# A graph network with its rounds written out and 112 instead of 96 edge tiles counted on TensorE

## What was changed

112 tiles are counted, the first 96 of them as before and 16 new ones with four nodes each, in two batches of eight; each pass gathers for 42 rounds instead of 43. A batch takes 15 slots instead of 20: 8 that count, 6 that sum, 1 for the product; its additions are spread over the next 8 slots. On TensorE, VectorE and ScalarE the rounds of a pass are written out instead of looped over (GpSimd's loop stays). A node step is spread over 3 ticks in the first pass and 10 in the second, one tick per slot, where it had 4 slots; the last step takes three blocks of nodes. The accumulators are zeroed in the steps by VectorE, where GpSimd did it after the second pass.

```diff
-HEAD_BODIES = 6
+HEAD_BODIES = 7
-PHASES = ((3, 12, 4, HEAD_TILES // 2), (2, 16, 3, 0))
-BATCH_ROUNDS = 5
-BATCH_SLOTS = BATCH_ROUNDS * BODY
-BUILD_SLOTS = 11
-SUM_SLOTS = 7
+PHASES = ((4, 8, 2, 96), (3, 12, 4, 48), (2, 16, 3, 0))
+BATCH_SLOTS = 15
+BUILD_SLOTS = 8
+SUM_SLOTS = 6
+ADD_SLOTS = 8
+LAST_ADD_SLOTS = 4
...
+LAST = PAIRS - 2
+STAGES = LAST + 1
+LAST_BLOCKS = NODE_STS - LAST * PAIR
...
+            def due(slot):
+                for q in range(STAGES):
+                    tick = slot - ((FIRST_STAGE + q) * BODY + 1)
+                    if 0 <= tick < ticks:
+                        stages(tick, q, pair_of(q), FIRST_STAGE + q, PAIR if q < LAST else LAST_BLOCKS,
+                               SWAP < q < LAST)
...
-                for width, batch, count, tile in PHASES:
-                    with e.Fori(0, count) as m:
-                        for rr in range(BATCH_ROUNDS):
-                            i = m * BATCH_ROUNDS + (begin + rr)
...
-                with e.Fori(FIRST_STAGE + SWAP + 1, ROUNDS) as i:
-                    slots(i, True, (i - FIRST_STAGE, i - FIRST_STAGE, i))
+                end = ROUNDS * BODY
+                for i in range(ROUNDS):
+                    at = body(i, True)
+                    for s in range(BODY):
+                        at(s)
+                        if head is not None:
+                            head(i * BODY + s)
+                        due(i * BODY + s)
+                for slot in range(end, end + 2):
+                    due(slot)
                 after(ROUNDS, True)
-                with e.Fori(ROUNDS - FIRST_STAGE, PAIRS) as q:
-                    for s in range(BODY):
-                        stages(s, q, q)
+                for slot in range(end + 2, end + 2 + ticks):
+                    due(slot)
                 settle(e)
...
-            pool.wait_ge(ht_ready[1], PAIRS)
-            pool.wait_ge(h_add[1], HEAD_TILES)
-            nc.gpsimd.memset(ACC[:, 0, :], 0.0).then_inc(s_zero[0], 1)
-            pool.wait_ge(s_sum, TAIL)
-            nc.gpsimd.memset(ACC[:, 1, 0:TAIL * PAIR_COLS], 0.0).then_inc(s_zero[1], 1)
-            pool.wait_ge(s_sum, PAIRS)
-            nc.gpsimd.memset(ACC[:, 1, TAIL * PAIR_COLS:NODES], 0.0).then_inc(s_zero[1], 1)
             gathers(2, table_y)
...
-                    statistics(1, q, b * PAIR, PAIR)
-                    scale_and_shift(1, q, b * PAIR, PAIR)
-                if s == 3:
+                    statistics(1, q, b * PAIR, blocks)
+                if tick == 4:
+                    scale_and_shift(1, q, b * PAIR, blocks)
+                if tick == 6 and ready < GEN_BODIES:
+                    end = b * PAIR_COLS + blocks * P if q < LAST else NODES
+                    nc.vector.memset(ACC[:, 1, b * PAIR_COLS:end], 0.0).then_inc(s_zero, 1)
+                    if late:
+                        nc.vector.memset(ACC[:, 0, ds((q - (SWAP + 1)) * ZERO_COLS, ZERO_COLS)], 0.0
+                                         ).then_inc(s_zero, 1)
+                if tick == 9:
```

More of the change, by code:

```diff
@@ L95, with batches, share, pair_of @@
 IOTAS = HI * R * PHASES[0][0]
+def batches():
+    m, done = 0, 0
+    for width, batch, turns, tile in PHASES:
+        for turn in range(turns):
+            yield m, m * BATCH_SLOTS, width, batch, tile + turn * batch, done
+            m, done = m + 1, done + batch
+BATCHES = sum(turns for _, _, turns, _ in PHASES)
+assert BATCHES * BATCH_SLOTS + LAST_ADD_SLOTS <= (FIRST_STAGE + SWAP) * BODY
+assert FIRST_STAGE + LAST == ROUNDS
+def share(k, slots, count):
+    return range(k * count // slots, (k + 1) * count // slots)
+def pair_of(q):
+    return q + 1 if q < SWAP else q if q > SWAP else 0
 FAST_TILES = FAST_STS * ST_TILES
@@ L104, in build @@
     table_h = [nc.dram_tensor(f"table_h{n}", [rows, F], f32).ap()
-               for n, rows in enumerate((NODES, PAIRS * PAIR_COLS))]
-    table_y = nc.dram_tensor("table_y", [PAIRS * PAIR_COLS, F], f32).ap()
+               for n, rows in enumerate((NODES, NODE_STS * P))]
+    table_y = nc.dram_tensor("table_y", [NODE_STS * P, F], f32).ap()
     basis_t = nc.dram_tensor("basis_t", [NBAS, ALL_TILES * P], f32).ap()
@@ L285, in build @@
         s_sum = sem("sums_taken")
-        s_zero = [sem(f"sums_zeroed{h}") for h in range(2)]
+        s_zero = sem("sums_zeroed")
         r_mm = [sem(f"root_product{n}") for n in range(3)]
@@ L377, in rounds_of, with rgcn_loop, stage @@
             return e.value_load(NBR[0:1, 2:3], min_val=ROUNDS, max_val=GEN_BODIES)
-        def rgcn_loop(e, nb, body, stages, after, head=None, first=None):
-            def slots(i, fast, stage=None):
-                at = body(i, fast)
-                for s in range(BODY):
-                    at(s)
-                    if stage is not None:
-                        stages(s, *stage)
+        def rgcn_loop(e, nb, body, stages, ticks, after, head=None, first=None):
+            def stage(q, b, late, blocks=PAIR):
+                for tick in range(ticks):
+                    stages(tick, q, b, GEN_BODIES, blocks, late)
+            def due(slot):
[4 more added lines that the diff above has]
+                               SWAP < q < LAST)
             with e.If(nb > FAST_BODIES):
@@ L392, in rgcn_loop @@
                 with e.Fori(0, GEN_BODIES) as i:
-                    slots(i, False)
+                    at = body(i, False)
+                    for s in range(BODY):
+                        at(s)
                 after(GEN_BODIES, False)
                 with e.Fori(0, SWAP) as q:
[L396 to L401, removed]
-                        stages(s, q, q)
+                    stage(q, q + 1, False)
+                stage(SWAP, 0, False)
+                with e.Fori(SWAP + 1, LAST) as q:
+                    stage(q, q, True)
+                stage(LAST, LAST, False, LAST_BLOCKS)
                 settle(e)
@@ L406, in rgcn_loop @@
                     first(True)
-                begin, tiles, batches = 0, 0, 0
-                for width, batch, count, tile in PHASES:
-                    with e.Fori(0, count) as m:
-                        for rr in range(BATCH_ROUNDS):
-                            i = m * BATCH_ROUNDS + (begin + rr)
[L412 to L425, removed]
-                with e.Fori(FIRST_STAGE + SWAP + 1, ROUNDS) as i:
-                    slots(i, True, (i - FIRST_STAGE, i - FIRST_STAGE, i))
+                end = ROUNDS * BODY
+                for i in range(ROUNDS):
+                    at = body(i, True)
+                    for s in range(BODY):
+                        at(s)
+                        if head is not None:
[3 more added lines that the diff above has]
+                    due(slot)
                 after(ROUNDS, True)
-                with e.Fori(ROUNDS - FIRST_STAGE, PAIRS) as q:
-                    for s in range(BODY):
-                        stages(s, q, q)
+                for slot in range(end + 2, end + 2 + ticks):
+                    due(slot)
                 settle(e)
@@ L506, in _, with blocks_of @@
                         settle(sp)
-            def pair_of(q):
-                return q + 1 if q < SWAP else q if q > SWAP else 0
+            def blocks_of(q):
+                return PAIR if q < LAST else LAST_BLOCKS
             def rows_of(table, q):
                 b = pair_of(q) * PAIR
-                return table.rearrange("(c p) f -> p c f", p=P)[:, b:b + PAIR, :]
-            for q in range(PAIRS):
+                return table.rearrange("(c p) f -> p c f", p=P)[:, b:b + blocks_of(q), :]
+            for q in range(STAGES):
                 sp.wait_ge(t_ev[1], q + 2)
                 at = pair_of(q) * PAIR_COLS
-                sp.dma_start(rows_of(table_h[1], q),
-                             ACC[:, 0, at:at + PAIR_COLS].rearrange("p (c f) -> p c f", f=F)).then_inc(t_out[1][0], 16)
+                sp.dma_start(rows_of(table_h[1], q), ACC[:, 0, at:at + blocks_of(q) * P].rearrange(
+                    "p (c f) -> p c f", f=F)).then_inc(t_out[1][0], 16)
                 if q == SWAP + 1:
@@ L524, in _ @@
                     sp.dma_start(X[:, :, :], x_v).then_inc(s_x2, 16)
-            for q in range(PAIRS):
+            for q in range(LAST):
                 sp.wait_ge(t_ev[2], q + 2)
@@ L717, in _ @@
             link(nc.vector.memset(THR[:, 1:2], float(NODES)))
[L718 to L721, removed]
+            link(nc.vector.memset(THR[0:HEAD_TILES // SPAN_TILES, 1:2], float(PAIR_COLS - PHASES[0][0])))
+            for width, batch, turns, tile in PHASES:
+                link(nc.vector.memset(THR[0:(tile + batch * turns) // SPAN_TILES, 0:1], float(width)))
             nc.vector.tensor_scalar(FLAGS[:, 2:2 + SPAN_TILES], TST[:, 2, :], THR[:, 0:1], None, ALU.is_ge)
@@ L888, in add_products, with table_1_stages, table_2_stages @@
                     nc.vector.tensor_tensor(acc, acc, PS[:, B_PROD, 0:WINDOW], ALU.add).then_inc(add_done[n], 1)
-            def table_1_stages(s, q, b, i=None):
-                if s == 1:
```

(151 more changed lines are left out.)

134 lines of the change are left out of this document (45 added, 89 removed).

## The program it belongs to

```python
def _rgcn_conv(x, src, dst, edge_type, edge_weight, W, root, bias):
    xj = x[src]
    m = 0
    for r in range(4):
        m = m + (edge_type == r)[:, None] * (xj @ W[r])
    m = m * edge_weight[:, None]
    return segment_sum(m, dst, num_segments=x.shape[0]) + x @ root + bias

ew = (edge_weight - edge_weight.min()) / (edge_weight.max() - edge_weight.min() + 1e-08)
h = relu(layernorm(x))
h1 = relu(_rgcn_conv(h, src, dst, type, ew, W1, root1, b1))
x = x + _rgcn_conv(h1, src, dst, type, ew, W2, root2, b2)
h = relu(layernorm(x))
y0, y1 = linear(h)                 # table of rows for the last convolution
g0, g1 = y0[src], y1[src]
w = relu(edge_attr_10 @ W_fc1 / sqrt(10)) @ W_fc2 / sqrt(100)
...                                # four products of w, g and edge_attr_4, summed by dst
x = x + si(h) + 0.5 * linear2(sums)
```

## Baseline

| | |
|---|---|
| time, median of 3 runs | 2875.01 us (2870.46 to 2879.03) |
| time of the profiled execution | 2870.17 us |
| its span | 2868.4 us |
| TensorE busy | 2221.4 us (77%) |
| GpSimd busy | 2067.3 us (72%) |
| VectorE busy | 1683.1 us (59%) |
| ScalarE busy | 901.9 us (31%) |
| the chain that ended last | GpSimd 29%, issue 27%, TensorE 24%, VectorE 7%, DMA 6% |

### Profiler output for the unedited kernel

One profiled execution on the slowest core, in us unless ns is written; L12 is line 12 of the kernel. 1 busy time (PEld: TensorE's weight loads), 2 busy tenths in 40 slices (PEclk: granted clock), 3 DMA queues, 4 the chain that ended last, 5 costly groups with the idle time before them and its releaser, 6 DMA issues.

```text
span 2868.4 us, 54769 instructions
## 1 busy us (share of the span) xinstructions
PE 2221.4 (77%) x13558; PEld 1824.5 (64%) x13558; DVE 1683.1 (59%) x5821; ACT 901.9 (31%) x2568; POOL 2067.3 (72%) x2183
## 2 busy tenths in 40 slices
PE   2877778687766776877767766498898898999997
PEld 1666657676655565666756765366676666667676
DVE  6554455455433444554565644567777777777776
ACT  4222222132111221222332322234444444444443
POOL 3777777777776677777766777477777777777775
PEclk9998998999977889999998977779989989999998
DMA  8222222222242222222222222122222222222223
GB/s 224 60 53 53 52 53 57 59 60 59 60 107 52 52 53 53 53 53 52 61 54 54 54 59 58 29 56 57 56 57 57 56 57 57 57 56 57 56 57 85
DMA packets 112448, 176.16 MB, mean 61 GB/s; under 512 B 39210, under 2 KB 73080, under 8 KB 112234
## 3 DMA queue, kind: packets, MB, share of 16 engines
q0 software_dynamic: 70032, 145.37, 20.1%
q1 hardware_dynamic: 42282, 29.47, 3.6%
HBM read 161.52 MB, written 17.26 MB: 62 GB/s over the span
## 4 chain that ended last, share of the span: by engine, by line
POOL 29%; issue 27%; PE 24%; DVE 7%; DMA 6%; DVEq 3%; ACT 3%; ACTq 0%; POOLq 0%; SPq 0%
POOL GT L625 29%; PE PS L1453 6%; PE PS L1324 5%; PE PS L1342 4%; DMA GT<-table_y,STAGE 3%; PE PS L1366 2%; DMA GT<-table_h,STAGE 2%; DVE ACC L883 2%; PE PS L1419 2%; PE PS L1424 2%; DVE ACC L959 1%; DVEq L878 1%; DVE OH L933 1%; DVEq L863 1%; PE PS L1305 1%
## 5 line engine op out<-in xcount | busy, mean ns | idle before, releaser
L625 POOL DMA_INDIRECT GT<-table_h,STAGE x1376 | 1307.2, 950 | 481.6 <-issue 413.2
L625 POOL DMA_INDIRECT GT<-table_y,STAGE x784 | 739.9, 944 | 249.3 <-issue 225.8
L1342 PE MATMUL PS<-OH,GT 128*128 128x128 f32 x2752 | 573.5, 317 | 307.1 <-DMA GT<-table_h,STAGE 204.3
L1342 PEld LDWEIGHTS PS<-OH,GT 128*128 128x128 f32 x2752 | 437.5, 211 | 412.3 <-DMA GT<-table_h,STAGE 269.7
L883 DVE TENSOR_TENSOR ACC<-ACC,PS 128x32 f32 x1392 | 262.2, 188 | 605.8 <-PE PS L1324 411.8
L1162 ACT ACTIVATE SS<-PS 128x512 f32<-128x512 f32 x344 | 205.4, 597 | 1258.7 <-PE PS L1342 1258.7
L1453 PE MATMUL PS<-OH,ARENA 128*128 128x128 f32 x3136 | 449.7, 303 | 93.3 <-DVE ARENA L1013 93.3
L1453 PEld LDWEIGHTS PS<-OH,ARENA 128*128 128x128 f32 x3136 | 416.2, 214 | 119.6 <-DVE ARENA L1013 118.7
L1324 PE MATMUL PS<-SS,WREL 128*128 128x128 f32 x2768 | 430.1, 305 | 27.2 <-DVE ACC L883 24.3
L933 DVE TENSOR_SCALAR OH<-IOTA,V 128x128 f32<-128x128 f32 x1376 | 393.6, 359 | 51.2 <-issue 43.8
L1324 PEld LDWEIGHTS PS<-SS,WREL 128*128 128x128 f32 x2768 | 388.1, 217 | 44.3 <-DVE ACC L883 37.6
(11 more groups left out here) (141 smaller groups left out, 1784.3 us busy)
## 6 DMA issues: line engine op xcount, KB each, us to landing
GT<-table_h,STAGE POOLq DMA_INDIRECT x1376
GT<-table_y,STAGE POOLq DMA_INDIRECT x784
basis_t<-in_basis SPq DMA_DIRECT2D x1, 4000.0 KB
ARENA<-basis_t SPq DMA_DIRECT2D x200, 20.0 KB
table_h<-ACC SPq DMA_DIRECT2D x25, 128.0 KB
table_y<-TB SPq DMA_DIRECT2D x25, 128.0 KB, 1.8
out_x<-X SPq DMA_DIRECT2D x1, 2944.0 KB
X<-in_x SPq DMA_DIRECT2D x3, 768.0 KB, 11.6
```

What stands on the lines that cost most here:

```text
L625: pool.indirect_dma_start(out=GT[:, s * ST_TILES + j, :], out_offset=None, in_=table, in_offset=IDX(ap=STAGE[:, s, j:j + 1], axis=0)).then ...
L1342: last = nc.tensor.matmul(PS[:, B_OUT + s % 2, j * P:(j + 1) * P], rows, OH[:, s % 2, j, :], start=True, stop=True)
```

## A guess before measuring

Both relational passes were taken as bound by GpSimd's indirect gathers. 2875 - 40 (gathers) - 18 (ends of the passes) + 5 (waits inside the passes) = 2822 us, between 2785 and 2855; faster by over 0.3% 0.85.

## Timing with the edit

Run time went down by 3.0%.

The changed kernel takes 2787.82 us (median of 4 runs, 2785.40 to 2789.54) against 2874.16 us of the kernel before measured with it: a ratio of 0.9698, 95% interval 0.9681 to 0.9715. That is 86 us less, where 53 were forecast; the time lies at the lower end of the range. The span of the profiled execution fell from 2868.4 to 2785.6 us.

The account below looks back on a forecast made before the run.

Parts of the forecast that it names:

- The gathers: In both relational passes: 32 gathers fewer at 1.25 us each, 40 us gained, all of it on the path.
- TensorE's idle time takes the new counting: On TensorE: two more batches in each pass, at about 25 us each, fit into its idle time on average.
- price of a batch: On TensorE: about 25 us of sums and counts per batch, from a 400 us stretch read as three batches.
- Waits inside the passes: GpSimd's waits for staged slots: smoother steps give some back, fuller slots take more; 5 us lost in all.
- Waits for long code: Written-out rounds: engines waiting for instructions, 0.4 us in each of 336 slots, 134 us, near 2950 us; slower 0.08.
- The ends of the passes: GpSimd's waits at the first table and after the second pass: 18 of about 50 us taken as gained.

## Review

### Why the prediction was right in direction and short by more than a third

**The main cause.** The 86 us come from two things of about the same size. The 32 gathers not issued are 39 us: with 96 counted tiles in place of 112 the changed kernel took 2826.9 us instead of 2787.8. The rounds written out are 37 us: that edit alone took the kernel before from 2874.1 to 2836.8 us, 21 us of it in the second pass and 16 behind it. The zeroing moved off GpSimd gives 8 us (with it put back the changed kernel took 2795.4 us). The three make 84; they were taken from different kernels and sets of runs, so they may overlap by a little, and each is good to some 6 us. The forecast of 2822 us had the gathers and missed most of the rest; 2787.8 us lies 3 us above the lower end of its range, which held although one step had the wrong sign.

**The gathers: right.** The forecast was 32 gathers at 1.25 us each, 40 us, on the path because GpSimd issues without a pause through both passes. Measured 39.

**TensorE's idle time takes the new counting: right in the main.** Counting and row sums were forecast to fit. From 75 to 225 us of the span, where the new batches of the first pass lie, TensorE was busy for 123.5 of 150 us, before for 116.7, and GpSimd kept its pace but for one wait of 7.4 us (before 5.0). (The forecast took its price of a batch from a stretch that it read as three batches; it held three batches of sums, but counts of two and a quarter. The price of about 25 us hardly moves, 27 instead of 23.)

**Waits inside the passes: the wrong step.** The forecast said that smoother steps give a little back, fuller slots take more, and 5 us are lost. Instead the passes gained 15.7 us beyond their gathers: the second 20 (884.0 to 844.1 us, of which another 20 are its gathers), while the first lost 4. That is 21 of the 33 us by which the forecast is short.

The 20 us came with the rounds written out. Before, at a batch's end, VectorE made 16 additions in a row, then issued nothing for 2.9 us while its loop turned; TensorE missed its one-hots for 8.8 us, and GpSimd, for which ScalarE stages indices three slots ahead, ran out of them. Three batch ends cost 22.5 us, 19.8 of it at the two where the loop turned. With the rounds written out alone these waits were gone and the second pass took 863.4 us, before any addition or step was spread. At eight other turns GpSimd lost nothing, five of them in the first pass, which gained only 1.2 us by the same edit. So a turn showed a cost only where it met both the bunched additions and the crowded steps of the second pass. The edit also took out register work of VectorE, 60 us of its sequencer at the one-hots of that pass; what this added to the 20 us is open.

**Waits for long code: a danger that was over-sized.** The forecast had counted the written-out rounds only as a danger, engines that wait for instructions, at 134 us; its 0.4 us a slot came from no row. In the passes of the changed kernel two gaps of 3.1 us show for nothing but issue: one of TensorE at the start of the first pass, with a wait of GpSimd of 7.4 us behind it (2.9 us with 96 counted tiles, where the gap is missing), and one of VectorE at the start of the second, with none behind it. Whether they are waits for code was not tried. Waits of VectorE's one-hots for nothing but issue fell from 20.6 to 3.5 us in the second pass (first before, then after; total us, times, longest us):

```profile
DVE OH L933 <- issue: 20.6, 21, 3.5
```

```profile
DVE OH L961 <- issue: 3.5, 3, 3.1
```

What in a turn takes the 2.9 us was not taken apart. In the trace the loop's branch takes VectorE 0.06 us, so the branch itself is a small part. The Trainium skill (Advanced Engine Details and Errata, Control Flow Timing) gives about 108 ns for a compare-and-branch; the trace shows 55 to 74 ns for it on VectorE and 76 to 221 ns on TensorE. Five turns of a shorter loop at the end of the same pass, four slots each instead of 20, left VectorE's one-hots gaps of 0.3 us at most, which points to the length of the body.

**What the spreading is for.** The forecast called fuller slots a cost, and they would have been one: with the additions put back in one slot and the steps back in one round, the changed kernel took 2815.9 us, 28 more, with 21.5 us of GpSimd's waits for staged slots from 1440 to 1640 us (3.0 in the changed kernel). With one of the two put back it took 2791.5 and 2787.7 us. So the spreading is what lets a batch be 15 slots long; on 20 slots written out it was not needed to keep the pace (870.8 and 863.4 us for the two passes with bunched additions and crowded steps; 870.5 and 863.6 with both spread, 96 tiles and 15 slots).

**The ends of the passes: mechanism in part, size short.** 18 us were forecast, out of 50.3 us of waits, from one step fewer and from the memsets' move to VectorE; measured 26.4 (3.0 at the first table, 23.4 after the second pass). The waits themselves fell by 15.0 us, to 12.4 and 22.9; the other 11.4 us are the memsets' own time, which the forecast left out. It read the wait of 24.3 us as a memset's turn; that memset waited for the sums of the last node step, and the memsets ahead of it delayed that step by stopping VectorE: in the kernel before, a small operation of the last steps took 10.04 us beside them, and with zeroing put back on GpSimd it took 10.37 us and the stretch 29.9 instead of 22.9 us. With the rounds written out alone the step came ahead of the memsets and the stretch fell from 46.3 to 30.3 us. How much the merged last step gives by itself was not tried.

### What to carry to other kernels

When a queue that is filled some slots ahead feeds the bounding engine, look for places where delays of different engines meet. Here a loop turn with bunched additions stalled nothing away from the crowded steps of the second pass, and bunched additions or crowded steps alone cost next to nothing; bunched and crowded together cost 28 us in batches of 15 slots, and nothing in batches of 20 until the loop came on top, which cost 20 us. Crowded steps with a loop but spread additions were not tried. Mean busy shares say nothing of that; the list of single waits above 1 us, with their times, does. A loop whose body is hundreds of instructions long is worth writing out where its turn falls on the engine that feeds the others: writing it out gave 21 us in one pass here and 1 us in the other.

### What the runs showed of the hardware

A memset on GpSimd can hold up VectorE: a tensor_scalar on 128x2 float32 elements in SBUF took 10.04 us (10.37 with zeroing put back on GpSimd in the changed kernel) instead of 0.17 to 0.20, until two memsets of 5.66 and 5.02 us had ended, while tensor_tensor operations on equally small tiles ran beside the first memset in 0.16 us. The Trainium skill (SBUF — State Buffer, Who interferes with whom) says that copies and tensor_scalar can use the port pair that VectorE shares with GpSimd, that whichever engine is first holds it for the whole instruction, and that tensor_tensor does not meet a GpSimd operation that only writes; the trace agrees for tensor_scalar and tensor_tensor, and shows the wait to last through two memsets in a row.

The rounds written out, and nothing else, loaded more code: 147 instruction packets of 1.81 MB in place of 134 of 1.32 MB. A turn of the loop of 20 slots cost VectorE 2.9 to 3.5 us without issue at batch ends of the second pass, a turn of the loop of four slots 0.3 us at most.
